# Layer 1's recurrence: values and gates computed ahead and selected per step, gates shifted one step, temporaries in PSUM, 64 steps a turn

### What does this kernel compute?

```python
def step(S, inp):
    logits_t, k_t, v_t, beta_t, q_t = inp      # v = x @ Wv, beta = sigmoid(x @ Wbeta + b), for every token
    ...
    kn = k_t / (norm(k_t) + 1e-6)
    retrieved = einsum('bnij,bnj->bni', S, kn)
    delta = v_t - retrieved
    outer = delta[..., :, None] * kn[..., None, :]
    S_upd = tanh(beta_t[..., None] * S + outer)
    S_new = (1.0 - w) * S + w * S_upd          # w: weight of the two best blocks, else 0
    Sq = einsum('bnij,bj->bni', S_new, q_t)
    block_out = Sq * (Sq * sigmoid(Sq))
    out_t = einsum('bn,bnd->bd', sm, block_out)
    return S_new, out_t
```

### Which lines change?

- The values of all tokens are computed ahead of the loop into `v`, and the gates, sigmoid included, into `beta` (shifted by one step, so that a step's columns hold the gate that the next step needs). ScalarE copies 128 columns of each into `vb` once per half turn.
- In a step one product of 256 columns with a selection matrix (`own`, made of ones and zeros) brings the step's values and the next gates from `vb` into a PSUM bank. It replaces the value product and the gate product of 128 columns each, the spreading of tokens, the bias product and the sigmoid. It also waits for the last `bS`.
- `outer`, `wT`, `arg` and `T` lie in PSUM, and `bS` is formed with the gate read from PSUM. `kT`, `S`, `bS`, `aS`, `kS` stay in SBUF.
- Most of the copies of coefficients and the copy of results move from VectorE to ScalarE. The shifted copy of the keys is dropped and read at an offset of one.
- The loop body holds 64 steps and runs 16 times.
- The product that nothing reads takes 512 columns in place of 256.

```diff
-STEPS = 32
-PARTS = 1
+STEPS = 64
...
+        xp=b[0], kn=b[1], wt=b[2], v=b[3], qd=b[4], lg=b[5], ex=b[6], tmp=b[7], sq=b[8], beta=b[5],
+        own=b[6].rearrange("p (s c) -> p s c", c=P),
+        S=[cut(0, 128), cut(128, 128)], aS=cut(256, 128), bS=cut(384, 128), kT=cut(512, 128),
+        kS=[cut(640, 128), cut(768, 128)], qd_c=cut(896, BATCH * STEPS), vb=[cut(1152, 256), cut(1408, 256)],
+        kn_c=by_step(2048), w_c=by_step(2304), om_c=by_step(2560), knext_c=by_step(2816), kw_c=by_step(3072),
+        ko_c=by_step(3328),
+        step_bank=core.bank[0:2], outer=core.bank[2][:, 0:128], wT=core.bank[2][:, 128:256],
+        arg=core.bank[3][:, 0:128], T=core.bank[3][:, 128:256], out_bank=[core.bank[4], core.bank[7]],
...
+    def all_tokens(bank, weight, g, start, ahead=0):
+
+        for m in range(4):
+            for b in range(BATCH):
+                at = b * SEQ + (4 * g + m) * HALF_STEPS + ahead
+                mm = nc.tensor.matmul(bank[32 * b:32 * b + 32, m * P:(m + 1) * P], u["xp"][:, at:at + HALF_STEPS], weight,
+                                      start=start, stop=True, skip_group_check=True)
+        return mm
+
+    for g in range(TILES):
         if g >= 2:
-            pe.wait_ge(*e.after("beta0", g - 2))
-        for m in range(4):
-            mm = logits(g, m)
-        mm.then_inc(*e.did(("logits0", g)))
-    pe.wait_ge(*e.after("beta0", G - 1))
-    pe.wait_ge(*e.after("coefficients"))
-    values(0, ("v0",))
+            pe.wait_ge(*e.after("v_kept", g - 2))
+        all_tokens(core.bank[g % 2], w("wv"), g, True).then_inc(*e.did(("v_all", g)))
+    for g in range(TILES):
+        if g >= 2:
+            pe.wait_ge(*e.after("beta_kept", g - 2))
+        if g == TILES - 1:
+            pe.wait_ge(*e.after("xp_pad"))
+        bank = core.bank[2 + g % 2]
+        nc.tensor.matmul(bank, core.half[:, TILE:TILE + P], core.half[:, 0:TILE], start=True, stop=False,
+                         skip_group_check=True)
+        all_tokens(bank, w("wbeta"), g, False, ahead=1).then_inc(*e.did(("beta_all", g)))
+
+    def value_and_beta(s, label):
+
+        nc.tensor.matmul(u["step_bank"][s % 2][:, 0:2 * P], u["own"][:, s % HALF_STEPS, :], u["vb"][s // HALF_STEPS], start=True, stop=False, skip_group_check=True).then_inc(*e.did(label))
...
-                nc.tensor.matmul(core.bank[s % 2 * 2 + h][:, 0:HALF], core.c("negblock32"),
-                                 at(u["kS"][(s - 1) % 2], h), start=False, stop=False, skip_group_check=True)
...
+            before, back = (s - 1) % STEPS, {} if s else {"back": 1}
+            bank = u["step_bank"][s % 2][:, 0:P]
+            pe.wait_ge(*e.after("kS", before, **back))
+            nc.tensor.matmul(bank, core.c("negblock32"), u["kS"][before % 2], start=False, stop=False, skip_group_check=True)
+            pe.wait_ge(*e.after("kT", before, **back))
+            nc.tensor.matmul(bank, core.c("negblock32"), u["kT"], start=False, stop=True,
+                             skip_group_check=True).then_inc(*e.did(("delta", s)))
+            pe.wait_ge(*e.after("S", before, **back))
...
-            values((s + 1) % STEPS, ("v", (s + 1) % STEPS))
-
-            g, m = (s // 4 - 1) % G, s % 4
-            if m == 0:
-                pe.wait_ge(*e.after("xrep", g, back=int(s < 4)))
-                pe.wait_ge(*e.after("beta", (g - 2) % G, back=int(s < 8)))
-            mm = logits(g, m)
-            if m == 3:
-                mm.then_inc(*e.did(("logits", g)))
...
-            nc.tensor.matmul(core.bank[1][:, 0:2 * P], core.half[:, 0:P], core.half[:, 0:2 * P], start=True, stop=True,
+            read_out(before, ("Sq", before))
+            pe.wait_ge(*e.after("outer", before, **back))
+            pe.wait_ge(*e.after("bS", s, **back))
+            if s + 1 == HALF_STEPS:
+                pe.wait_ge(*e.after("vb", 1))
+            if s + 1 == STEPS:
+                pe.wait_ge(*e.after("vb", 0))
+            value_and_beta((s + 1) % STEPS, ("v", (s + 1) % STEPS))
+            nc.tensor.matmul(core.bank[5], core.half[:, 0:P], core.half[:, 0:TILE], start=True, stop=True,
...
+            act.wait_ge(*e.after("arg", s))
+            nc.scalar.activation(u["T"], u["arg"], ACT.Tanh).then_inc(*e.did(("T", s)))
+            h = 0 if s >= HALF_STEPS else 1
+            start = after if h == 0 else turn * STEPS + HALF_STEPS
+            chore = s % HALF_STEPS
+            if chore == 2:
+                copy_steps("w_c", "wt", h, start, ("w_c", h))
+            if chore == 3:
+                copy_steps("knext_c", "kn", h, start, ("knext_c", h))
+            if chore == 4:
+                copy_steps("kn_c", "kn", h, start, ("kn_c", h))
+            if chore == 5:
+                act.wait_ge(*e.after("Sq", HALF_STEPS - 1 if h == 0 else STEPS - 1))
+                copy(u["qd_c"][:, h * P:(h + 1) * P], u["qd"][:, bass.ds(start * BATCH, P)], ("qd_c", h))
+            if chore == 6:
+                done = turn * STEPS if h == 0 else earlier_turn + HALF_STEPS
+                keep_out(h, bass.ds(done, HALF_STEPS), ("out", h))
+            if chore == 7:
+                act.wait_ge(*e.after("v", HALF_STEPS - 1 if h == 0 else STEPS - 1, **({"back": 1} if h else {})))
+                copy_tile("v", h, start * BATCH, None)
+            if chore == 8:
+                copy_tile("beta", h, start * BATCH, ("vb", h))
...
+    ident = core.c("ident").rearrange("p (b s) -> p s b", b=BATCH).unsqueeze(3).broadcast_to([P, HALF_STEPS, BATCH, 32])
+    copy(u["own"].rearrange("p s (b j) -> p s b j", b=BATCH), ident, "own")
+    act.wait_ge(*e.after("beta_kept", TILES - 1))
+    copy(u["vb"][0][:, 0:P], u["v"][:, 0:P])
+    copy(u["vb"][0][:, P:2 * P], u["beta"][:, 0:P], "vb_first")
...
+            dve.wait_ge(*e.after("delta", s))
+            tt(cut(u["outer"]), cut(u["step_bank"][s % 2][:, 0:P]), spread(u["kn_c"], s), ALU.mult).then_inc(
+                *e.did(("outer", s)))
+            dve.wait_ge(*e.after("outer", s))
+            tt(u["arg"], u["outer"], u["bS"], ALU.add).then_inc(*e.did(("arg", s)))
+            half, chore = 0 if s >= HALF_STEPS else 1, s % HALF_STEPS
+            if chore == 4:
+                dve.wait_ge(*e.after("w_c", half))
+                rest_of_weight(half, ("om_c", half))
+            if chore == 5:
+                dve.wait_ge(*e.after("knext_c", half))
+                weigh_next_key(half)
+            dve.wait_ge(*e.after("T", s))
+            tt(cut(u["kT"]), cut(u["T"]), spread(u["kw_c"], s), ALU.mult).then_inc(*e.did(("kT", s)))
+            tt(cut(u["wT"]), cut(u["T"]), spread(u["w_c"], s), ALU.mult).then_inc(*e.did(("wT", s)))
+            dve.wait_ge(*e.after("aS", s))
+            if s > 1:
+                dve.wait_ge(*e.after("Sq", s - 2))
+            else:
+                dve.wait_ge(*e.after("Sq", STEPS - 2 + s, back=1 - s))
+            dve.wait_ge(*e.after("wT", s))
+            tt(new, u["wT"], u["aS"], ALU.add).then_inc(*e.did(("S", s)))
+            dve.wait_ge(*e.after("S", s))
+            tt(u["bS"], new, u["step_bank"][s % 2][:, P:2 * P], ALU.mult).then_inc(*e.did(("bS", ahead)))
```

More of the change, by code:

```diff
@@ L152 @@
 BLK, NST = 4, 32
-STEPS = 32
-PARTS = 1
+STEPS = 64
 HALF_STEPS = STEPS // 2
 CELL_TURNS = SEQ // STEPS
-NB = BLK // PARTS
-HALF = NB * NST
 FFN = 512
@@ L280, in __init__ @@
         self.x = sb("hidden", [P, TOK])
-        self.b = [sb(f"big{n}", [P, TOK + (BATCH * STEPS if n == 0 else 0)]) for n in range(9)]
+        self.b = [sb(f"big{n}", [P, TOK + int(n < 2)]) for n in range(9)]
         self.const_at, n = columns(constants())
@@ L412, in cells_buffers @@
     b = core.b
-    st = core.b[7]
-    cut = lambda a, n: st[:, a:a + n]
+    cut = lambda a, n: b[7][:, a:a + n]
+    by_step = lambda a: cut(a, BLK * STEPS).rearrange("p (n s) -> p n s", n=BLK)
     return dict(
[L416 to L424, removed]
+        xp=b[0], kn=b[1], wt=b[2], v=b[3], qd=b[4], lg=b[5], ex=b[6], tmp=b[7], sq=b[8], beta=b[5],
[6 more added lines that the diff above has]
+        arg=core.bank[3][:, 0:128], T=core.bank[3][:, 128:256], out_bank=[core.bank[4], core.bank[7]],
     )
@@ L485, in cells_tensor @@
[L485 to L488, removed]
-        if g >= 2:
-            pe.wait_ge(*e.after("beta0", g - 2))
-        for m in range(4):
-            mm = logits(g, m)
-        mm.then_inc(*e.did(("logits0", g)))
-    pe.wait_ge(*e.after("beta0", G - 1))
-    pe.wait_ge(*e.after("coefficients"))
-    values(0, ("v0",))
+    for k in range(core.to_act.filled - 4, core.to_act.filled):
+        pe.wait_ge(*e.after("drained", "to_act", core.to_act.phase, k))
@@ L502, in read_out @@
                          start=True, stop=True, skip_group_check=True).then_inc(*e.did(label))
-    with e.turns("time", SEQ // STEPS):
-        for s in range(STEPS):
-            at = lambda x, h: x[:, h * HALF:(h + 1) * HALF]
-            pe.wait_ge(*(e.after("kS", s - 1) if s else e.after("kS", STEPS - 1, back=1)))
-            for h in range(PARTS):
```

(195 more changed lines are left out.)

### Where does the old version spend its time?

The page is one execution under the profiler, slowest core; times in us unless marked ns, Lnnn a source line. Parts: engine busy times, 40 slices in busy tenths (PEclk is TensorE's granted clock), DMA queues, the critical chain, the costliest instruction groups (busy, mean ns, idle before and its releaser), DMA issues. The chain is left out here.

```text
span 9541.1 us, 245537 instructions
## 1 busy us (share of the span) xinstructions
PE 7287.1 (76%) x92569; PEld 4453.7 (47%) x92569; DVE 6764.2 (71%) x15000; ACT 3257.0 (34%) x5970; POOL 3224.7 (34%) x3982
## 2 busy tenths in 40 slices
PE   4888888888874826656845768888888888888887
PEld 3666666666621212223223345545455545454554
DVE  7777777777758475765485557777777777777776
ACT  2222222222243313223413334444444444444444
POOL 1333333333300000210040035555555555555553
PEclk7888888888887867656865779999999999999999
DMA  0000000000000000000000031111111111111111
GB/s 18 1 1 1 1 1 1 1 1 1 1 5 1 15 0 0 0 0 1 0 0 1 1 120 54 53 53 54 48 56 51 54 51 51 56 51 56 51 56 57
DMA packets 156976, 243.21 MB, mean 25 GB/s; under 512 B 21617, under 2 KB 136849, under 8 KB 150161
## 3 DMA queue, kind: packets, MB, share of 16 engines
q1 hardware_dynamic: 155920, 228.84, 7.8%
HBM read 187.06 MB, written 13.66 MB: 21 GB/s over the span
## 5 line engine op out<-in xcount | busy, mean ns | idle before, releaser
L2751 POOL TENSOR_TENSOR big<-big 128x512 f32<-128x512 f32 x776 | 1040.1, 1373 | 278.4 <-DMA big<-norms 270.7
L2741 POOL TENSOR_TENSOR big<-big 128x512 f32<-128x512 f32 x388 | 494.7, 1275 | 1819.8 <-DVE big L2583 1819.8
L882 POOL TENSOR_TENSOR big<-big 128x128 f32<-128x128 f32 x1024 | 518.3, 506 | 1569.7 <-DVE big L820 1567.4
L604 ACT ACTIVATE big<-big 128x128 f32<-128x128 f32 x1024 | 316.8, 309 | 1902.0 <-DVE big L778 1876.8
L1856 POOL TENSOR_TENSOR small<-big 128x480 f32<-128x480 f32 (+14 forms) x240 | 220.9, 954 | 2187.2 <-ACT big L1614 1866.5
L2158 PE MATMUL banks<-hidden,big 128*128 128x256 f32 x3104 | 828.9, 401 | 111.8 <-DVE big L2583 41.1
L514 PE MATMUL banks<-big,constants_on_chip 128*128 128x128 f32 x2048 | 533.3, 347 | 409.8 <-DVE big L811 408.2
L337 PE MATMUL banks<-big,constants_on_chip 128*128 128x512 f32 (+15 forms) x1088 | 533.5, 644 | 355.2 <-DVE big L1747 191.3
L337 PE MATMUL banks<-big,weights_even 128*128 128x512 f32 (+5 forms) x1152 | 620.5, 692 | 235.0 <-DVE big L1137 45.1
L2222 PE MATMUL banks<-big,hidden 128*32 128x512 f32 x6144 | 770.5, 600 | 4.1 <-ACT big L2473 4.1
L2201 PEld LDWEIGHTS banks<-big 32*32 32x32 f32 x49152 | 535.2, 103 | 471.8 <-issue 471.1
(11 more groups left out here) (349 smaller groups left out, 15896.3 us busy)
## 6 DMA issues: line engine op xcount, KB each, us to landing
big<-norms SPq DMA_DIRECT2D x776, 128.0 KB, 2.9
big<-qk SPq DMA_DIRECT2D x50, 512.0 KB, 4.8
big<-vo SPq DMA_DIRECT2D x25, 1024.0 KB, 5.8
weights_odd<-ffn SPq DMA_DIRECT2D x25, 537.5 KB, 4.6
hidden<-big SPq DMA_DIRECT2D x171, 64.0 KB, 12.9
hidden<-big SPq DMA_DIRECT2D x25, 256.0 KB, 3.8
hidden<-big SPq DMA_DIRECT2D x25, 255.8 KB, 4.0
big<-pairs SPq DMA_DIRECT2D x6, 1024.0 KB, 10.4
```

Of the source, the lines that this page charges most:

```text
L882: nc.gpsimd.tensor_tensor(full(u["kS"][s % 2]), full(S), by(u["ko_c"]), ALU.mult).then_inc(*e.did(("kS", s)))
L2741: self.nc.gpsimd.tensor_tensor(dst, cos, sin, ALU.add).then_inc(*e.did(("turned_pair", f, name, g)))
L2751: self.nc.gpsimd.tensor_tensor(x, x, u["norms"][:, n, g].unsqueeze(1).broadcast_to([P, 2, QTOK]), ALU.mult).then_inc(*e.did(("scaled", f, ...
```

### How fast was the old version?

| what | value |
|---|---|
| time, median of 3 runs | 9571.57 us (9569.17 to 9572.25) |
| profiled execution, its own time | 9542.88 us |
| its span in the trace | 9541.1 us |
| TensorE busy in the span | 7287.1 us (76%) |
| VectorE busy in the span | 6764.2 us (71%) |
| ScalarE, GpSimd busy | 3257.0 us (34%), 3224.7 us (34%) |
| granted TensorE clock, mean | 0.853 of full speed |
| in the loop, 400 to 1400 us: TensorE, VectorE, GpSimd, ScalarE busy | 821.24, 768.42, 371.45, 232.40 us |
| loop steps in the 1000 us from 1500 to 2500 us | 412 |

### Did it help?

Change in run time: -3.7%.

The kernel after takes 9210.9 us (median of 4 runs, 9196.68 to 9219.63) and the kernel before 9570.37 us (9553.28 to 9572.25): a ratio of 0.9627, 95% interval 0.961 to 0.9643, or about 360 us less. The forecast was 9365 us, at least 9240. The direction was right and the size too small.

A forecast was written before the change was run, and what follows sets the result against it. No engine was held full; the bound was each step's chain of VectorE's six operations, TensorE's delta and ScalarE's tanh. The sum was 9571.57 - 255 (gains) + 50 (PSUM handovers), about 9365 us, range 9240 to 9490 us.

The forecast's parts named there:

- the addition's two lengths: Sign in the time loop: the addition making arg takes 0.54 us beside GpSimd's second multiplication, 0.29 us after it ended.
- that term: In each loop step, with outer in PSUM, arg takes 289 ns, not 483: 0.194 us x 1024 = 199 us less.
- the allowance: In each loop step, handovers through PSUM, which no row prices, cost 0.05 us, 50 us in all.
- Fewer ends of turns: At the loop's turn ends, costing VectorE 2.75 us each: 16 fewer save 44 us.
- The shorter way into the loop: Ahead of the loop, values and gates fit beside VectorE's lone work; first copies and sigmoids go: some 12 us less.
- The longer unused product: On TensorE in each step: at most another 0.306 us; longer waits for delta at low clock, about balanced by steadier clock.
- The feared way to a slower kernel: In the loop, bS wait and longer unused product delay delta; TensorE sets each step: 0.306 us x 1024 more, about 9630 us.
- tight ring: In each loop step, VectorE's six operations, TensorE's delta and ScalarE's tanh, one after another; taken as the bound, 2.42 us.

### Why was the prediction right in its cause and wrong in its size?

The forecast was 9365 us; measured were 9210.9 us against 9570.37 us. The main cause of the gain is the place of `outer`: VectorE's addition that makes `arg` read two SBUF operands and was held until GpSimd's multiplication had ended. With `outer` alone moved to PSUM in the kernel before, it took 9335.28 us in place of 9571.33 us, 236 us less, about two thirds of the gain, and with `outer` alone moved back to SBUF the kernel after took 9329.02 us, 118 us more.

- The prediction read that cause from the addition's two lengths, 0.54 us beside GpSimd and 0.29 us without it, and put it at 0.194 us a step, 199 us. The addition fell from 483 to 300 ns in the kernel after, so the mechanism was right. With `outer` alone moved in the kernel before, the addition's time over the loop fell by 199 us, as forecast. Moving `outer` was worth more than that term all the same: 236 us by the medians and 225 us in the traces of the loop. In that run TensorE's granted clock in the loop rose from 0.87 to 0.94 with nothing changed in its products, and VectorE's wait for delta over the loop fell from 63.0 to 39.7 us.
- The step that failed is the allowance "0.05 us a step, 50 us" against the gain for handovers through PSUM. It had the wrong sign, and no row stood behind it. With `wT`, `arg` and `T` in PSUM beside `outer`, the kernel before took 9276.98 us where unchanged it took 9556.19 us, 279 us less, against 236 us less with `outer` alone; in the traces of the loop the three further places bring 46 us. The tanh takes 262 ns there in place of 309. VectorE's operations take 289 to 300 ns, against 284 to 292 ns in SBUF, so a cost on VectorE there is, but of 6 to 8 ns for each result written to PSUM. The allowance made about 95 of the 154 us between forecast and measurement: 50 added to the time where some 46 came off.
- Fewer ends of turns were put at 44 us and gave 42.6 us: VectorE's waits at them went from 85.2 us for 31 to 42.6 us for 15.
- The shorter way into the loop was put at 12 us and gave 8 us.
- The longer unused product was held to cost TensorE up to 0.306 us a step and to be about balanced by a steadier clock. The sum came out right, but by luck: there was nothing to balance. It took 387 ns in place of 306, and with 256 columns in place of 512 the kernel after took 9206.04 us, no difference, at a clock of 0.96 in place of 0.98 and with a wait for delta of 18.3 us in place of 17.8. With 512 in place of 256 the kernel before took 9555.6 us, 16 us less. In the latter the clock rose to 0.96, but the addition's mean rose to 512 ns, from 480: steps that no longer waited for delta now waited at the addition.
- The feared way to a slower kernel, TensorE setting each step because of the wait for `bS` and the longer product, did not come. VectorE waited only 17.8 us for delta in the whole loop.
- One term was missing from the sum. In the kernel before, every fourth tanh starts 0.08 us later behind its addition than the others, where the program also waits for the value product before it overwrites a token's copies. In the kernel after none does. That is 0.08 us x 256 = 20 us; that this wait is the cause was not tried alone.

The account, by the traces: up to the last `outer` the kernel after is 346 us ahead (360 us for the whole kernel by the medians). Of these `outer` makes 225, the other three places 46, ends of turns 43, the way in 8 and the late tanhs 20, together 342. Only the places were tried by themselves; the ends of turns, the way in and the late tanhs are read from the traces. The values and gates computed ahead, the copies moved to ScalarE and the longer body were not tried alone. Beyond these 20, 8 and 43 us, the account leaves about 4 us for them.

The Trainium skill, "SBUF — State Buffer", section "SBUF: two separate sides", says that GpSimd shares a pair of ports with VectorE, that a VectorE instruction with two SBUF inputs meets a GpSimd instruction reading SBUF there, and that the one which starts first keeps the other out entirely. The traces agree on the meeting: the addition ended 0.14 to 0.15 us after GpSimd's multiplication, whether it began 0.01 us or 0.11 us behind it, and with one operand in PSUM it took 0.30 us beside it. As an addition alone takes 0.29 us and only 0.14 us of this one lay behind the end of the other, the traces do not show that it was kept out entirely. The Trainium skill, "ScalarE: Activation LUTs", section "Step-by-step: what each stage is for", says that ScalarE is closer to PSUM and that writing there is faster than to SBUF. The tanh's 262 against 309 ns agree; both its source and its result moved, so the share of each is not shown.

### What carries over to other kernels?

When one instruction of a tight ring is much longer than its like, look at what runs beside it and at where its operands lie; in a ring of 1024 steps, one operand moved from SBUF to PSUM was worth 236 us of 9571. Look for a second wait behind each wait that a change removes: a higher clock took more than a third off the wait for TensorE (63.0 to 35.9 us) and left the step almost as long. And price a new place of an operand from a row or leave it at zero: a guessed cost may be a gain.

### What did the runs show of the hardware?

- GpSimd was held up as well. Its first multiplication took 506 ns while VectorE formed `bS` from two SBUF operands at the same time, also in the kernel before with four places in PSUM. With the gate read from PSUM it took 406 ns in the kernel after. This was off the ring. The place of the gate was not changed alone, so the meeting as the cause rests on these rows.
- A float32 operation of 128 x 128 on VectorE takes nearly the same from and to PSUM as from and to SBUF: 289 to 300 ns against 284 to 292 ns. Of that, a result in PSUM makes 6 to 8 ns (284 to 290, 285 to 293, 292 to 299 ns) and one operand in PSUM nothing (292 ns before, 291 to 292 ns then).
- The end of a turn costs VectorE 2.75 us with a body of 32 steps and 2.84 us with one of 64. The Trainium skill, "Runtime: NRT & Kernel Launch", section "Instruction fetch mechanics", tells of a stall for fetching when a taken branch leaves the pages at hand. No run here shows that fetching is what these ends wait for.
- TensorE's granted clock was higher when the same products came in shorter steps, and when the unused one was longer: 0.87 at 2.43 us a step and 0.94 at 800 / 363 = 2.20 us with the same products, and 0.96 at 800 / 333 = 2.40 us with 512 unused columns in place of 256. In the kernel after, at 2.09 us a step it was 0.98 with 512 and 0.96 with 256, and both took the same time.
